# Setup of the second stage moved from the head of the engine programs into the pieces of the first group

**Profiler page.** The page is one execution under the profiler, slowest core; times in us unless marked ns, Lnnn a source line. Parts: engine busy times, 40 slices in busy tenths (PEclk is TensorE's granted clock), DMA queues, the critical chain, the costliest instruction groups (busy, mean ns, idle before and its releaser), DMA issues. The chain is left out here.

```text
span 1423.5 us, 42644 instructions
## 1 busy us (share of the span) xinstructions
PE 1330.3 (93%) x15368; PEld 1159.1 (81%) x15368; DVE 1219.2 (86%) x3055; ACT 1124.7 (79%) x3341; POOL 935.1 (66%) x1140
## 2 busy tenths in 40 slices
PE   4579999999999999999999999999999999999896
PEld 4468888888888888888888888888888888888775
DVE  3688989988999898898989899898989989899772
ACT  3466888888888888888878888878888887887764
POOL 3236766776676777666677667667666766776653
PEclk8799999999999999999999999999999999999988
DMA  5021111122212012221202222111222211121110
GB/s 182 9 64 65 60 62 40 49 73 72 72 57 71 28 62 73 72 73 59 59 29 72 72 73 72 58 43 46 72 72 73 73 57 43 45 65 54 54 46 23
DMA packets 41134, 86.94 MB, mean 61 GB/s; under 512 B 5728, under 2 KB 10976, under 8 KB 40928
## 3 DMA queue, kind: packets, MB, share of 16 engines
q1 hardware_dynamic: 40064, 83.81, 18.7%
q10 hardware_dynamic: 864, 0.42, 0.1%
HBM read 75.53 MB, written 8.68 MB: 59 GB/s over the span
## 5 line engine op out<-in xcount | busy, mean ns | idle before, releaser
L867 DVE SCALAR_TENSOR_TENSOR ACC<-bank,cw,ACC 128x250 f32<-128x250 f32 (+2 forms) x576 | 267.6, 469 | 7.7 <-ACT ACC L1323 1.3
L1398 ACT ACTIVATE PC<-bank,stc 128x128 f32<-128x128 f32 x512 | 182.4, 394 | 29.0 <-DVE stc L976 29.0
L303 PE MATMUL bank<-xnT,wnl 128*128 128x256 f32 x640 | 195.4, 305 | 5.8 <-DVE xnL L802 3.6
L721 DVE TENSOR_REDUCE sta<-bank 128x4 f32<-128x512 f32 x256 | 169.3, 683 | 31.9 <-PE bank L363 31.9
L303 PE MATMUL bank<-xnL,wnh 128*128 128x256 f32 x640 | 179.0, 280 | 0.0
L303 PE MATMUL bank<-xnT,wnh 128*128 128x256 f32 x640 | 179.0, 280 | 0.0
L891 DVE TENSOR_TENSOR_SCAN L<-DB,id 128x1024 f32<-128x1024 f32 x64 | 149.7, 2339 | 11.9 <-DMA DB<-dec_scratch 11.8
L1233 ACT ACTIVATE PTA<-bank 128x512 f32<-128x512 f32 x256 | 132.2, 605 | 29.9 <-PE bank L400 26.7
L1539 POOL TENSOR_TENSOR xa<-xa,xt 128x256 f32<-128x256 f32 x64 | 46.6, 729 | 155.0 <-DVE xa L757 155.0
L1566 POOL TENSOR_TENSOR DX<-XC,pc 128x512 f32<-128x512 f32 x64 | 126.1, 1970 | 29.1 <-DVE Y L919 27.7
L1614 POOL TENSOR_TENSOR PC<-PC,stc 128x512 f32<-128x512 f32 x128 | 131.7, 1039 | 10.0 <-DVE stc L983 10.0
(11 more groups left out here) (198 smaller groups left out, 4439.4 us busy)
## 6 DMA issues: line engine op xcount, KB each, us to landing
DB<-dec_scratch SPq DMA_DIRECT2D x64, 512.0 KB, 6.2
cT<-in_cT SPq DMA_DIRECT2D x64, 256.0 KB, 3.0
xT<-in_xT SPq DMA_DIRECT2D x32, 256.0 KB, 2.9
xt<-in_xt SPq DMA_DIRECT2D x32, 256.0 KB, 2.8
out_x<-X SPq DMA_DIRECT2D x32, 256.0 KB, 3.6
QM<-qm_rows SPq DMA_DIRECT2D x32, 128.0 KB, 4.8
XC<-in_win SPq DMA_DIRECT2D x2, 644.0 KB, 7.9
wout<-in_wout SPq DMA_DIRECT2D x1, 512.0 KB, 9.3
```

What stands on the lines that cost most here:

```text
L303: mm = e.matmul(t[:, c0:c0 + T], wt[:, k, m:m + 128], x[:, k, :], start=(n == 0), stop=(n == 5))
L721: e.tensor_reduce(sta[ns % 4][:, 4 * j:4 * j + 4], t[:, :].rearrange("p (i k) -> p i k", i=4), AX_X, ALU.max, negate=True).then_inc(s_mA, 1)
L867: e.scalar_tensor_tensor(out=w, in0=t[:, 0:T].rearrange("p (b t) -> p b t", b=NB)[:, :, 0:125 + k], scalar=cw[:, c, k:k + 1], in1=w, op0=A ...
L1398: op = e.activation(PC[n % 4][:, p, :], t[:, p * 128:(p + 1) * 128], ACT.Exp, bias=stc[g % 4][:, 4 * i + p:4 * i + p + 1], accum_out=stc[g ...
```

**Timings so far.**

| what | value |
|---|---|
| median of three runs | 1430.92 us (1430.16 to 1439.91) |
| the profiled execution: its time, and its span | 1425.35 us, 1423.5 us |
| TensorE busy, share of the span | 1330.3 us, 93% |
| VectorE | 1219.2 us, 86% |
| ScalarE | 1124.7 us, 79% |
| GpSimd | 935.1 us, 66% |
| DMA, mean | 61 GB/s |

**Computes.**

```python
# layer 0: cross attention, 16 heads of 16, query rows masked
q, k, v = relu(x @ Wq + bq), relu(ctx @ Wk + bk), relu(ctx @ Wv + bv)
a = softmax(where(mask, q @ k.T / sqrt(16), 1e-9))
x = layernorm(a @ v + x) * gamma + beta
# layer 1a: Mamba-2 block, 8 heads of 64, 128 states
z, xBC, dt = split(rms(x) * norm_w @ in_proj_w)          # 1288 columns
xBC = silu(conv4(xBC) + conv_b); dt = softplus(dt + dt_bias)
h_t = h_{t-1} * exp(-dt * exp(A_log)) + dt * xh_t * B_t;  y_t = h_t @ C_t + D_skip * xh_t
x = x + rms(y * silu(z)) * gnorm_w @ out_proj_w
# layer 1b: cross attention, 8 heads of 32, keys with a padding mask
x = x + softmax((ln(x) @ Wq) @ (ctx @ Wk).T / sqrt(32) + mask) @ (ctx @ Wv) @ Wo
```

**Change tried.**

`late` (VectorE, GpSimd) and `prepare` (ScalarE) are gone. Their operations stand in pieces of group 0 (on GpSimd in one of group 1), ahead of the waits of those pieces; the rounded copies of the input projection go from VectorE to ScalarE, as do those of the first layer's key and value weights. The split of the value bias goes from three bfloat16 parts to two float32r parts. The loads of the input projection, convolution and layer norm parameters are issued in step 13, those of the other weights in step 14, behind those of the second `x` and `ctx`. The loops start at another piece of the same round, with some neighbours exchanged, and `USES` has other banks.

```diff
         def sync(e):                     # ahead of the loop
             e.dma_start(qm_rows...).then_inc(d_qr, 16)
-            for out, in_ in ((gam...), (bet...), (cw...), (h8...)):
-                e.dma_start(out, in_).then_inc(d_small, 16)
-            for k in range(2):
-                e.dma_start(stage[k], a["win"][:, k, :]).then_inc(d_win, 16)
-            e.dma_start(wout[:, :, :], a["wout"]).then_inc(d_wout, 16)
...
             for s in range(STEPS):
-                if s == 15:
+                if s == 13:
+                    for k in range(2):
+                        e.dma_start(stage[k], a["win"][:, k, :]).then_inc(d_win, 16)
+                    for out, in_ in ((cw...), (h8...), (gam...), (bet...)):
+                        e.dma_start(out, in_).then_inc(d_small, 16)
+                if s == 14:
+                    e.dma_start(wout[:, :, :], a["wout"]).then_inc(d_wout, 16)
                     for out, in_, done in ((w1[0], "wk1", d_late), (w1[1], "wv1", d_late),
                                            (wq1u, "wq1", d_wq1), (wo[:, :, :], "wo", d_late)):
                         e.dma_start(out, a[in_]).then_inc(done, 16)
-                dec_in(s - 18, 1)
-                load_u(s - 18)
-                load_x(s - 14)
-                dec_out(s - 17)
-                load_t(s - 16)
-                load_c(s - 14)
-                store(s - 20)
-                load_m(s - 14)
-                dec_in(s - 17, 0)
+                store(s - 19)
+                load_m(s - 12)
+                dec_out(s - 15)
+                load_t(s - 14)
+                dec_in(s - 15, 0)
+                dec_in(s - 15, 1)
+                load_u(s - 15)
+                load_x(s - 11)
+                load_c(s - 11)
...
         def tensor(e):                   # the loop
             for s in range(STEPS):
+                y(s - 4, 1)
+                o(s - 4, 0)
+                cp(s - 3, 1)
+                tn(s - 2, 0)
+                z(s - 3, 0)
+                cp(s - 3, 2)
                 wp(s - 6, 0)
-                tn(s - 2, 0)
...
-                y(s - 3, 1)
-                o(s - 3, 0)
-                cp(s - 2, 1)
-                z(s - 2, 0)
-                cp(s - 2, 2)
...
         def vector(e):                   # nl, input projection's low parts
+                    if g == 0 and k == 0:
+                        for kk in range(2):
+                            e.wait_ge(z_nh, 3 * kk + 3)
+                            ... (wdt low parts)
+                            e.tensor_tensor(wnl[:, kk, :], stage[kk][:, 0:1280], wnh[:, kk, :].bitcast(F32), ALU.subtract)
                     e.wait_ge(s_nh, 2 * g + 2)
...
                     # scan
+                    if ns == 0:
+                        masks()
                     e.wait_ge(d_db[b], 16 * (g + 1))
...
                     # ahead of the loop
             low(wql, wq_f, wqh, z_lo)
-            e.wait_ge(d_wk, 16)
-            e.tensor_copy(wkh[:, :, :], wk_f).then_inc(z_hi, 1)
-            e.wait_ge(s_hi, 1)
-            low(xL, xT[:, :, :], xH, s_xl)
-            e.wait_ge(z_hi, 2)
-            low(wkl, wk_f, wkh, z_lo)
-            e.wait_ge(d_wv, 16)
-            e.tensor_copy(wvh[:, :, :], wv_f).then_inc(z_hi, 1)
-            e.wait_ge(s_hi, 2)
-            low(cL, cT[:, :, :], cH, s_cl)
-            e.wait_ge(z_hi, 3)
-            low(wvl, wv_f, wvh, z_lo)
             e.wait_ge(d_pq, 16 * 3)
             ... (kb)
+            e.wait_ge(s_hi, 1)
+            low(xL, xT[:, :, :], xH, s_xl)
+            e.wait_ge(z_kh, 1)
+            low(wkl, wk_f, wkh, z_lo)
             e.wait_ge(d_row, 32)
-            parts(bvr[:, :], 256, vbias[:, :], 0.25)
-            e.wait_ge(z_v, 1)
+            step(e.tensor_scalar(bh, bvr[:, :], 0.25, None, ALU.mult))
+            e.scalar_tensor_tensor(out=bl, in0=bvr[:, :], scalar=0.25, in1=bh.bitcast(F32), op0=ALU.mult, op1=ALU.subtract)
+            e.tensor_scalar(s2, bh.bitcast(F32), sel[:, 0:1], None, ALU.mult)
             e.wait_ge(d_id, 16)
             e.tensor_scalar(onesr[:, :], ident[:, :], 0.0, 1.0, ALU.mult, ALU.add).then_inc(z_oh, 1)
+            e.scalar_tensor_tensor(out=vbias[:, :], in0=bl.bitcast(F32), scalar=sel[:, 1:2], in1=s2, op0=ALU.mult, op1=ALU.add)
+            e.wait_ge(s_hi, 2)
+            low(cL, cT[:, :, :], cH, s_cl)
+            e.wait_ge(z_kh, 2)
+            low(wvl, wv_f, wvh, z_lo)
-            def late():                  # wnh, wdt, wnl, keep, negm, maskb, negA
...
             for s in range(STEPS):
-                if s == 1:
-                    late()
...
         def scalar(e):                   # split_c
+                    if g == 0:
+                        e.wait_ge(d_wk, 16)
+                        e.activation(wkh[:, :, :], wk_f, ACT.Copy).then_inc(z_kh, 1)
+                        e.wait_ge(d_wv, 16)
+                        e.activation(wvh[:, :, :], wv_f, ACT.Copy).then_inc(z_kh, 1)
...
                     # eA
+                    if n == 0:
+                        e.wait_ge(d_late, 48)
+                        for hi, w in ((wk1h, w1[0]), (wv1h, w1[1])):
+                            e.activation(hi[:, :, :], w, ACT.Copy).then_inc(z_1h, 1)
                     e.wait_ge(s_sT, 2 * g + u // 4 + 1)
...
                     # n1
+                    if ns == 0:
+                        e.wait_ge(z_wz, 4)
+                        ... (wnh, wdt high parts, negA, id8)
+                    if ns == 1:
+                        ... (wout scaled, wait d_wout)
                     e.wait_ge(s_x2, ns + 1)
...
-                if s == 2:
-                    prepare()            # id8, wk1h, wv1h, wout, wq1
...
         def gpsimd(e):                   # qm
+                if g == 1 and m == 1:
+                    ... (wait d_small; cw; wait d_win; stage scaled in four pieces)
+                    for i, (hi, lo) in enumerate(((wk1h, wk1l), (wv1h, wv1l))):
+                        e.wait_ge(z_1h, i + 1)
+                        e.tensor_tensor(lo[:, :, :], w1[i], hi[:, :, :].bitcast(F32), ALU.subtract).then_inc(z_1l, 1)
```

More of the change, by code:

```diff
@@ L137, in program @@
             sem(n) for n in ("z_ones", "z_pad", "z_wz", "z_wo2", "z_cw", "z_wq1", "z_ea", "z_bq", "z_neg", "z_v", "z_split"))
-        z_id8, z_hi, z_lo, z_sq = (sem(n) for n in ("z_id8", "z_hi", "z_lo", "z_sq"))
+        z_id8, z_hi, z_kh, z_nh, z_lo, z_sq = (sem(n) for n in ("z_id8", "z_hi", "z_kh", "z_nh", "z_lo", "z_sq"))
         s_hi, s_xl, s_cl = (sem(n) for n in ("s_hi", "s_xl", "s_cl"))
@@ L208, in program @@
         s1, s2 = SQ[:, 2, :].bitcast(BF16), Y[1][:, 0:256]
+        bh, bl = (L[:, 2 * i:2 * i + 2, :].rearrange("p a b -> p (a b)").bitcast(F32R) for i in range(2))
         cv = lambda x: x.rearrange("p (c t) -> p c t", c=4)
@@ L281, in sync @@
             for s in range(STEPS):
-                if s == 15:
+                if s == 13:
+                    for k in range(2):
+                        e.dma_start(stage[k], a["win"][:, k, :]).then_inc(d_win, 16)
+                    for out, in_ in ((cw[:, :, :], a["convp"]), (h8[:, :, :], a["heads"].rearrange("a (b c) -> a b c", b=2).to_broadcast([128, 2, 8])),
+                                     (gam[:, :], bcast(a["gamma"], 256)), (bet[:, :], bcast(a["beta"], 256))):
+                        e.dma_start(out, in_).then_inc(d_small, 16)
+                if s == 14:
+                    e.dma_start(wout[:, :, :], a["wout"]).then_inc(d_wout, 16)
                     for out, in_, done in ((w1[0], "wk1", d_late), (w1[1], "wv1", d_late),
@@ L681, in tensor @@
                 ot(s - 2, 1)
+                tC(s - 5, 2)
+                k1(s - 4, 1)
+                bx(s - 3, 0)
+                ht(s - 4, 0)
                 q(s, 0)
-                bx(s - 3, 0)
-                k1(s - 4, 1)
                 gm(s - 3, 0)
-                ht(s - 4, 0)
                 ht(s - 4, 1)
-                tC(s - 5, 2)
                 q(s, 1)
@@ L695, in tensor @@
                 q1(s - 4, 0)
+                nt(s - 2, 0)
                 q1(s - 4, 1)
@@ L797, in nl @@
                         e.wait_ge(s_dp, g - 1)
+                    if g == 0 and k == 0:
+                        for kk in range(2):
+                            e.wait_ge(z_nh, 3 * kk + 3)
+                            e.tensor_tensor(wdt[:, kk, 0, 8:16], stage[kk][:, 1280:1288], wdt[:, kk, 0, 0:8].bitcast(F32), ALU.subtract)
+                            e.tensor_scalar(wdt[:, kk, 1, 8:16], stage[kk][:, 1280:1288], 0.0, None, ALU.mult)
+                            e.tensor_tensor(wnl[:, kk, :], stage[kk][:, 0:1280], wnh[:, kk, :].bitcast(F32), ALU.subtract).then_inc(z_split, 1)
                     e.wait_ge(s_nh, 2 * g + 2)
@@ L1033, in vector, with masks @@
                 e.tensor_scalar(kb[:, i, :], pc[:, 2:4], par[:, i:i + 1], None, ALU.mult).then_inc(z_sq, 1)
+            e.wait_ge(s_hi, 1)
+            low(xL, xT[:, :, :], xH, s_xl)
+            e.wait_ge(z_kh, 1)
```

(189 more changed lines are left out.)

43 lines of the change are left out of this document (8 added, 35 removed), and 22 rows, old and new, of the table USES.

**Forecast.** The prediction took TensorE to bound the steady state. Head gaps saving 17.5 us, less 3 us lost, gave net 14.5 us, counted as 15, to 1416 us; range 1402 to 1428.

**Outcome.** The kernel now needs 2.5% less time.

The changed kernel takes 1399.8 us (median of four executions, 1396.6 to 1401.32) against 1434.88 us for the kernel before, run beside it (1430.16 to 1439.91): a ratio of 0.9752, 95% interval 0.9706 to 0.9798. That is 35 us less.

The account below looks back on a forecast made before the run.

Parts of the forecast that it names:

- It keeps that cyclic order apart from small swaps, so I count nothing there.: Steady state, 200 to 1300 us: TensorE's cyclic order stays apart from small swaps, so no gain was counted.
- The three gaps at the head, 17.5 us: First 60 us: three TensorE standstills of 3.28, 7.82 and 10.44 us would shrink, saving 17.5 us together.
- The bias gap: TensorE's 3.28 us stop before the value projection, waiting for VectorE's bias split and ones matrix: 2.5 us saved.
- the gap for the keys: TensorE's 7.82 us stop before the first scores, waiting for keys that ScalarE evicts at 26.20: 6 us saved.
- the one for the maxima: TensorE's 10.44 us stop while VectorE prepares second-stage weights and mask before group 0's maxima: 9 us saved.
- 3 us lost: Work moved into the second stage and first exponentials, partly falling into waits, gives back 3 us beyond TensorE clock gains.
- The other side, 1437 us: Swaps and new banks stall TensorE half a microsecond in 32 groups, 16 us; late weights hold exponentials 5 us: about 1437.

**Why the time fell by more than was forecast.**

The kernel fell by 2.5%, 1434.88 to 1399.8 us; the forecast was 1416 us, with 1402 as the lower bound.

**Main cause.** In each group the decay goes from VectorE to DRAM and comes back, broadcast, for VectorE's scan. In the kernel before, SyncE issued its two loads behind a ctx load, the output store and a mask row. In 16 scans the decay was late, by up to 1.3 us; the late scan held up the layer norm and the maxima of the scores behind it, TensorE stopped for VectorE 13 times, 14.5 us in all, and 13 of the 27 steady periods, from one group's final addition to the next, took 41.9 to 42.7 us in place of 41.1. The change issues these loads ahead of those three transfers. Moving them alone, in the kernel before, took 1404.89 us against 1440.63 us, a ratio of 0.9757 next to 0.9752 for the whole change. The change protects against it a second time: its new order of pieces begins the scan 9.35 us after the copy of the decay, not 8.53 us. The changed kernel with the loads put late again still had a ratio of 0.9799, and its scan waited 6 times.

**"It keeps that cyclic order apart from small swaps, so I count nothing there."** This step, no gain in the steady part between 200 and 1300 us, is the one that failed. The steady part gave 12.7 of the 26.1 us of the profiles. The medians differ by 35 us, and the profiled execution of before was a quick one (1425.35 us), so its share there is probably larger; no trace of a slower execution of before shows it. The sign that could have been read was in the diff and in the list of waits together: the diff moved the decay loads in SyncE's loop, and the scan had 11.8 us of waits for exactly these loads. TensorE's busy share of 97.6% hid it, for the long periods are only 0.8 to 1.6 us longer.

**The three gaps at the head, 17.5 us.** The prediction took 2.5, 6 and 9 us off the three stops of TensorE in the first 60 us. Right, and nearly to size: they shrank by 3.3, 6.5 and 8.6 us, 18.4 in all. The bias gap went entirely, the gap for the keys fell from 7.82 to 1.33 us, the one for the maxima from 10.44 to 1.86 us. The product behind the third gap began 20.6 us earlier, at 26.11 in place of 46.73 us. The split of the bias went from ten VectorE operations to four (eleven to five with the ones matrix), not from eleven to four, which changes nothing here.

**"3 us lost".** The prediction let 3 us of this gain be given back, as the moved work falls in part into waits of the second stage. Too small: 9.3 us were given back, for at the first final addition only 11.3 of the 20.6 us were left. TensorE had new gaps of 5.42 us, before the transposes of the second sequence's normalised rows, where ScalarE first scaled the output weights, and of 5.01 us, where the maxima and the layer norm of the next group waited behind the mask's split, 76.58 to 81.36 us, and the first scan. The moved setup did not only fall into waits. Behind the third gap and up to the first final addition TensorE's idle time rose from 17.1 to 25.7 us. That the two gaps make up the loss is read from the trace and was not tried apart.

**The setup in the total.** The kernel with the moved setup alone had its first final addition at 187.32 us (198.88 before), yet its median fell only from 1440.63 to 1433.12 us. The long periods stayed: its profiled execution had 15 stops of TensorE for VectorE, 25.8 us, and its 27 periods took 22.1 us more than in the profile of before. Its executions spread from 1410.91 to 1440.73 us. With setup and decay loads both moved the kernel took 1401.55 us, 3.3 us less than with the decay loads alone; the profiles differ by 10.2 us. The profile of the changed kernel is only 4.1 us below that of the decay loads alone: 10.9 us less up to the first final addition, but 3.2 us more in the 27 periods and 3.6 us more in the emptying. How much of the head's gain the median keeps, between these two figures, stays open.

**The other side, 1437 us.** As the strongest way to a slower kernel the prediction named half a microsecond of stall per group from new banks, and a hold-up of 5 us by the late weights. ScalarE waited 1.85 us for the late weights before the first exponentials, and the steady period is 41.2 us against 41.1 us for the old order with the decay in time: about 0.1 us per group is what the new order and banks cost. This rival had the right place, the steady part, and the wrong sign.

**The scatter.** A late decay costs more than its own delay. In the kernel with the setup alone, a scan that was 0.93 us late led to a stop of 2.02 us; the granted clock was 0.59 in the 4 us behind it, and the period 3.1 us longer. The clock does not fall each time. With the output store alone put behind the decay loads, a stop of 2.02 us was followed by a clock of 1.00 and a period of 43.0 us, and the next group's stop of 2.03 us by 0.57 and 44.2 us. In the kernel before, three stops of 2.0 us were all followed by 1.00. The Trainium skill, "TensorE: Matmul & The Clock Gate", section "Part 1: The HAM clock gate", says that the array runs at 1.2 GHz when it has idled and 2.4 GHz when busy. The trace agrees with both levels: 0.57 to 0.59 lies near the lower, 1.00 is the upper. The executions took 1430 to 1440 us before and 1397 to 1401 us after. That the number of groups that are hit, and of clock falls, varies between executions would explain this scatter; with one trace for each kernel it is not shown.

**What to carry to other kernels.**

When a kernel is nearly bound by one engine, list its period group by group and not as a mean: two kinds of period can be a race that is lost in some groups, as here in 13 of 27, and the waits of the slow kind name the cause. On the queue that issues transfers, put the round trip that an engine waits for in this group ahead of prefetches and stores for which nobody waits yet, and look at the transfers beside it, not only at its place. Work moved from the head into "waits" of a later stage is to be counted as coming back unless a row shows that the engine waits there: here 9.3 of 20.6 us came back.

**What was not expected of the hardware.**

- An earlier issue need not mean an earlier landing. The same two loads of 512 KB landed 6.2 us after issue with ctx, store and mask row ahead, 7.0 us with ctx and mask row ahead and the store behind, 5.7 us with all three behind, and 5.4 us in the changed kernel. The Trainium skill, "DMA: Bandwidth & Descriptors", section "Queues, rings and completion order", says that on each DMA engine the descriptors of a ring are consumed in ring order. The figures for the loads with and without ctx and mask row ahead, 7.0 and 5.7 us, agree with it. Why the loads took longer with the store behind them (7.0 us) than ahead of them (6.2 us) was not found.
- The issue of the output store took 0.44 us or less in most groups of before and 1.2 to 1.5 us in 7 of 32, and everything behind it in the queue shifted by that. What lengthened it was not found.
- The emptying differed by 5.7 us between the kernel before and the one with the decay loads first, with the same TensorE work: from the last final addition but one to the end of the span the kernel before took 13.5 us at a granted clock of 0.57, the other 10.9 us at 1.00. That is 2.6 of the 5.7 us.
- VectorE and GpSimd took longer where they met in the kernel before: GpSimd's split of x took 3.06 us where it ran under a late scan and 1.26 us behind a scan in time, and the layer norm operation that ran beside its end took 1.44 in place of 0.46 us. That one slows the other is read from this overlap and was not tried apart.
